# Third attention layer: two heads packed into three 128-row tiles instead of four heads in 82-row tiles

## Chip, cores and metric

The kernel runs on one core of a Trainium2 chip. The metric is the device time of one execution in microseconds, and the median of several runs is what is compared.

## What is computed

The kernel is a whole model of nine layers on a batch of 8 sequences of 164 tokens (36 from an image, 128 from text) with 64 features. The change touches one layer only, the third attention layer. Cut to what matters, its reference is:

```python
q, k, v = heads(x @ Wq + bq), heads(x @ Wk + bk), heads(x @ Wv + bv)   # 8 heads of 64
scores = q @ k^T / 8
penalty = where(int(abs(scores) * 1618) % 9 in (0, 3, 6), 1 / PHI, 1.0)
attn = softmax(scores * penalty)
attn = attn * (sin(C1 * attn) * exp(-attn * attn / PHI) + cos(C2 * attn))
out = (attn @ v) heads joined @ Wo + bo
```

Here x is the layer's normed input, PHI is the golden ratio, and C1 and C2 are constants. The layer's result is added to h.

## The kernel before

The batch is worked in two streams of four sequences. Every layer is a set of four Python generators, one for each engine (tensor, scalar, vector, gpsimd), that emit instructions and yield between them. The lists TURNS say how many pieces of one stream and then of the other each engine emits; the order of the work on each engine is thus written out by hand. For this layer they run nearly all of stream 0's pieces and then nearly all of stream 1's, so the layer is passed twice, one pass after the other. All waits are semaphores that the pieces name.

The function is `attn3` (from L2781). A stream has two groups of two sequences, and a group has `STEPS` = 8 steps, numbered j = 0 to 15 over the stream. A step takes 82 query rows (half a sequence, `TP`) of four heads against all 164 keys. Its tiles are 82 partitions by 4 x 164 = 656 fp32 columns. What a step passes through:

- `queries_keys` and `values` (TensorE) project the inputs. The output projection is folded into the values' weights. VectorE (`queries`) and ScalarE (`keys`, `values`) copy the results out of PSUM.
- `scores(j)`: four matmuls on TensorE, keys of 64 rows in either half of the array, 164 columns streamed each, into two PSUM banks (L2932). Score banks are double-buffered.
- `size(j)` (ScalarE, L3008) takes the scaled magnitude. `floor`, `keep` and `filtering` (VectorE, L3159, L3163, L3170) build the penalised scores `e` in SBUF, and `peaks` (L3178) the negated row maxima.
- `exponentials(j)` (ScalarE, L3034): four activations of 164 columns, one for each head, with the row sums accumulated in `total`.
- `recip` and `diagonal` (VectorE, L3182, L3188): `diagonal` builds four 82 x 82 diagonal matrices out of the identity and the reciprocals (328 columns).
- `turn_scaled(j)` (TensorE, L2895): eight matmuls of 82 x 82 with `e` as stationary and a diagonal as moving operand. They transpose and scale at once; the result, keys by queries, lies in two PSUM banks. For the first group there is one pair of banks (`SCALED`), so the next turning waits for both copies of this one.
- `copy_scaled` and `whole_turns` (ScalarE for the first group, mostly VectorE for the second) read it into `z` and into `frac` rounded to whole turns; `rest` (VectorE, L3206) keeps the fraction of a turn.
- `square` and `damping` (exp), `sines` and `cosines` (ScalarE), `product` (VectorE, L3218, sine times damping), `sum_up` (VectorE, L3224, plus cosine) and the last product on GpSimd (L2852, times z, into `frac`).
- `weigh(j)` (TensorE, L2909): eight matmuls with the values (82 x 64) as stationary operand. `copy_out` (ScalarE, L3067) brings a finished tile to SBUF, `turn_out` (TensorE, L2918, L2921) turns it back and adds the bias, and `add_out` (VectorE, L3153) adds it to h.

On each engine the pieces of neighbouring steps are woven. VectorE runs, in step t of the first part, floor(t), recip(t-2), keep(t), diagonal(t-2), filtering(t), peaks(t) and rest(t-4); queries of the second group come in steps 2 to 5. The first eight steps of the scores are group 0's; scores of group 1 run on through its first 8 score steps while group 0 is finished. I call the parts of a pass: A, score steps 0 to 9 with the turning of group 0; B, score steps 10 to 15, the values and group 0's damping; C, the products of group 0; D, the exponentials' end and turning of group 1; E, its products and the way out.

## Time and profile before

| | us |
|---|---|
| three timed runs | 1203.68, 1196.92, 1195.24 |
| median | 1196.92 |
| span of the profiled execution | 1200.1 |

| engine | busy us | share of the span | instructions |
|---|---|---|---|
| TensorE, matmuls | 924.4 | 77% | 6776 |
| TensorE, weight loads | 599.0 | 50% | 6776 |
| VectorE | 819.8 | 68% | 1790 |
| ScalarE | 500.2 | 42% | 1073 |
| GpSimd | 221.3 | 18% | 214 |

The span runs from the first to the last instruction of the profiled execution; a timed run holds a little more around it. The profiled execution's own time is not listed apart; of the three runs only 1203.68 is above the span, by 3.6 us. Busy shares are means over nine layers with different limits, so a stage has to be read by itself. Times in the rows are microseconds from the span's start; a duration with "xN" covers N instructions that are merged into one row. An instruction's duration reaches about 0.08 us into the next one's on VectorE, so start-to-start distances are used for sums. On TensorE one fp32 matmul leaves two weight loads and two matmul records. PE is TensorE's matmuls, PEld its weight loads, DVE VectorE, ACT ScalarE, POOL GpSimd. PEclk is the mean granted TensorE clock: 1.00 is 2.4 GHz and 0.50 is 1.2 GHz.

### The profile page before, as it was taken

Reading aid. Unit: us, or ns where it says so; the run is one execution under the profiler, and the core shown is the slowest. Engines: PE = TensorE matmul, PEld = TensorE weight load, DVE = VectorE, ACT = ScalarE, POOL = GpSimd, SP = SyncE. Lnnn points to the kernel's source line nnn. Section 1 sums busy time; section 2 is a strip of 40 time slices with the busy share of each in tenths; the row PEclk is TensorE's granted clock in tenths of the full one; section 3 lists DMA queues with packets and bytes.
Section 4 is the critical chain, followed back from the end, with each engine's and each line's share of the span. In section 5 each row is a group of like instructions: output and inputs, shape, how many; then the busy total and the mean of one; then the engine's idle time right before and its main releaser. Section 6 shows DMA issues by size and latency. Waiting matters only on the chain.

```text
span 1200.1 us, 18501 instructions
## 1 busy us (share of the span) xinstructions
PE 924.4 (77%) x6776; PEld 599.0 (50%) x6776; DVE 819.8 (68%) x1790; ACT 500.2 (42%) x1073; POOL 221.3 (18%) x214
## 2 busy tenths in 40 slices
PE   3677678998877888897868788998865568746687
PEld 2233345553846665573446564333634546436565
DVE  7885866656557732954866464666987969988664
ACT  1653642113030234244434212323886738868332
POOL 0450531100000101012424100000005140050400
PEclk7796885779578988988879665999675557655588
DMA  7000000000000000000000000000000000000000
GB/s 233 4 1 1 1 1 1 1 1 0 1 1 2 2 2 1 2 2 2 1 1 1 1 2 1 1 1 1 1 1 1 1 1 1 1 1 1 1 7 6
DMA packets 3004, 8.59 MB, mean 7 GB/s; under 512 B 1593, under 2 KB 1593, under 8 KB 2721
## 3 DMA queue, kind: packets, MB, share of 16 engines
q1 hardware_dynamic: 2914, 7.41, 2.0%
q8 instruction: 54, 0.88, 0.3%
q14 instruction: 36, 0.29, 0.1%
HBM read 7.08 MB, written 0.34 MB: 6 GB/s over the span
## 4 chain that ended last, share of the span: by engine, by line
PE 51%; DVE 24%; ACT 9%; issue 7%; POOL 2%; DVEq 0%; ACTq 0%; POOLq 0%
PE banks L2682 3%; PE banks L1148 3%; PE banks L2895 3%; PE banks L2697 3%; DVE attn_damp L3224 2%; PE banks L770 2%; DVE ffn_maxima L1845 2%; PE banks L1475 2%; PE banks L1267 2%; PE banks L1905 2%; PE banks L1626 2%; PE banks L1781 2%; DVE attn_damp L3218 2%; DVE xn L1085 1%; PE banks L1796 1%
## 5 line engine op out<-in xcount | busy, mean ns | idle before, releaser
L587 POOL TENSOR_TENSOR sums<-sums,neg_half 82x4 f32<-82x4 f32 x44 | 44.7, 1027 | 398.9 <-DVE sums L544 398.9
L2852 POOL TENSOR_TENSOR attn_frac<-attn_damp,attn_z 82x656 f32<-82x656 f32 x32 | 65.3, 2044 | 217.7 <-DVE attn_damp L3224 217.7
L2909 PE MATMUL banks<-attn_frac,attn_vals 82*64 82x82 f32 x512 | 43.6, 350 | 73.5 <-POOL attn_frac L2852 73.4
L2895 PE MATMUL banks<-attn_diag,attn_e 82*82 82x82 f32 x512 | 72.7, 335 | 8.3 <-DVE attn_diag L3188 6.7
L2895 PEld LDWEIGHTS banks<-attn_diag,attn_e 82*82 82x82 f32 x512 | 69.5, 247 | 16.7 <-DVE attn_diag L3188 13.6
L2909 PEld LDWEIGHTS banks<-attn_frac,attn_vals 82*64 82x64 f32 x512 | 36.1, 224 | 82.2 <-issue 56.6
L707 POOL TENSOR_TENSOR mamba_drive<-mamba_spread_b,mamba_dtx 128x328 f32<-128x328 f32 x64 | 56.7, 889 | 60.1 <-ACT mamba_spread_b L861 29.7
L986 DVE TENSOR_TENSOR_SCAN mamba_state<-banks,mamba_drive 128x328 f32<-128x328 f32 x64 | 53.4, 835 | 13.7 <-issue 7.0
L3224 DVE TENSOR_TENSOR attn_damp<-attn_damp,attn_qf 82x656 f32<-82x656 f32 x32 | 59.2, 1860 | 0.0
L770 PE MATMUL banks<-mamba_prod,p_embed 128*128 128x328 f32 x128 | 50.7, 482 | 4.1 <-DVE mamba_y L977 3.6
L3034 ACT ACTIVATE attn_e<-attn_e,attn_peak 82x164 f32<-82x164 f32 x128 | 53.4, 422 | 0.0
L1932 ACT ACTIVATE ffn_probs<-banks 82x984 f32<-82x984 f32 x32 | 30.6, 983 | 50.6 <-PE banks L1796 50.3
L3310 ACT ACT_TABLE_LOAD x27 | 34.6, 1283 | 38.2 <-DVE ffn_z L1194 14.2
L2736 ACT ACTIVATE ffn2b_act<-banks 128x328 f32<-128x328 f32 (+1 forms) x44 | 19.5, 444 | 60.8 <-PE banks L2682 60.8
L1626 PE MATMUL banks<-low,xT 128*82 128x512 f32 x64 | 36.5, 713 | 10.0 <-DVE attn_vals L1715 10.0
L2932 PE MATMUL banks<-attn_kf,attn_qf 64*82 64x164 f32 x256 | 33.9, 395 | 13.5 <-DVE attn_e L3170 11.9
L2755 DVE TENSOR_TENSOR ffn2b_hh<-ffn2b_act,banks 128x328 f32<-128x328 f32 (+1 forms) x44 | 21.7, 495 | 31.3 <-PE banks L2682 20.5
L1475 PE MATMUL banks<-attn_vals,attn_probs 82*82 82x65 f32 x256 | 40.1, 298 | 3.4 <-DVE attn_prod L1550 3.3
L861 ACT ACTIVATE mamba_spread_b<-banks 128x328 f32<-128x328 f32 x64 | 28.3, 443 | 31.4 <-PE banks L742 31.2
L2682 PE MATMUL banks<-ffn2a_x2T,p_rest 64*128 64x328 f32 (+1 forms) x176 | 40.5, 540 | 1.0 <-DVE ffn2b_hh L2755 0.5
L1845 DVE TENSOR_REDUCE ffn_maxima<-banks 82x4 f32<-82x328 f32 x64 | 38.6, 659 | 3.7 <-PE banks L1808 3.2
L2023 POOL TENSOR_TENSOR ffn_ov<-ffn_ov,ffn_nonzero 82x128 f32<-82x128 f32 x32 | 14.6, 474 | 130.8 <-DVE ffn_ov L2202 130.7
(423 smaller groups left out, 2385.4 us busy)
## 6 DMA issues: line engine op xcount, KB each, us to landing
p_rest<-p_rest_dram SPq DMA_DIRECT2D x1, 2476.0 KB
low<-p_low_rest_dram SPq DMA_DIRECT2D x1, 1524.5 KB
patches<-p_patches_dram SPq DMA_DIRECT2D x3, 288.0 KB, 4.0
p_pairs<-p_pairs_dram SPq DMA_DIRECT2D x1, 514.0 KB
p_scan<-p_scan_dram SPq DMA_DIRECT2D x1, 419.5 KB
p_narrow_rest<-p_narrow_rest_dram SPq DMA_DIRECT2D x1, 381.0 KB
h<-p_text_dram SPq DMA_DIRECT2D x2, 164.0 KB
out_dram<-h SPq DMA_DIRECT2D x4, 82.0 KB
```

What stands on the lines that cost most here:

```text
L707: pool.tensor_tensor(drive[:, q % 3, :], spread_b[:, q % 3, :], dtx[:, g, :], ALU.mult).then_inc(drive_ready, 1)
L770: pe.matmul(S[:, 0:COLS], w.ident[:, :], prod[:, q % 3, :], start=(q % QG == 0), stop=(q % QG == QG - 1)).then_inc(y_sum, 1)
L986: dve.tensor_tensor_scan(state[:, q % 3, :], decay_bank(q), drive[:, q % 3, :], 0.0, ALU.mult, ALU.add).then_inc(scanned, 1)
L1475: last = pe.matmul(o, pr[:, t * TP:(t + 1) * TP], vals[:, 2 * b, hd, :], start=True, stop=(t == 0))
L1626: pe.matmul(ps[2 * (i % 3) + c][0:TP, :], xT[:, g, u * TP:(u + 1) * TP], wt[:, :, :].rearrange("p h n -> p (h n)"), start=True, stop=True) ...
L1845: last = dve.tensor_reduce(out, both[:, :, :, (0, TP)[t]:(TP, W3)[t]], X, ALU.max)
L2682: last = pe.matmul(ps[2 * (q % 2) + i][0:CHUNKS2[c], 0:COLS], w.f2_w13[half, 128 * c:128 * c + CHUNKS2[c]], x2T[half, g, :], start=True, s ...
L2852: pool.tensor_tensor(flat(frac, i), flat(damp, i), flat(z, i), ALU.mult).then_inc(a_ready, 1)
L2895: last = pe.matmul(ps[scaled_bank(j) + par][0:TP, (2 * c + t) * TP:(2 * c + t + 1) * TP], e[:, i, par, c, t * TP:(t + 1) * TP], diag[:, j ...
L2909: last = pe.matmul(ps[OTHER + tile % 2][par * D:(par + 1) * D, 0:TP], vals[:, 2 * (tile // 2) + t, hd * D:(hd + 1) * D], frac[:, j % STEPS ...
L3034: last = act.activation(head, head, ACT.Exp, bias=peak[:, i, m:m + 1], accum_out=total[:, i, m:m + 1])
L3224: dve.tensor_tensor(flat(damp, i), flat(damp, i), cosine(j), ALU.add).then_inc(sum_ready, 1)
```

## The change

A step now takes one sequence and two heads (a pair) with all 164 queries of each, 328 rows. They are packed into three tiles of 128 rows, called slots: slot 0 holds the first 128 queries of the first head, slot 1 the same of the second head, and slot 2 the last 64 queries of both, one head in each half. So 28 rows of each head are computed twice and their second copy is not used. A step's tiles are 128 partitions by 3 x 164 = 492 columns. There are still 8 steps a group (2 sequences x 4 pairs), and every piece keeps its place on its engine.

With it go these edits. The scores become five matmuls. The diagonals and their tile go; `even_out` scales `e` in place with three instructions of 164 columns, with the reciprocal as a scalar for each partition. `turn_scaled` becomes four real transposes and two small matmuls against the 64 x 64 identity, and its result fills one PSUM bank instead of two, so turning is double-buffered from the start. In the turned tiles keys are split as the first 100 (`FIRST`) and the last 64 (`REST`), and the values are laid out to match: `vals` for 100 keys, `vals_rest` for 64 keys of both heads of a pair. `weigh` becomes four matmuls with 164 streamed columns. There are four copies out of 164 columns instead of eight of 82. In TURNS the only new numbers are ScalarE's 111 for 115, since it has four pieces less.

```diff
-    step = [2, 2, SEQ]
-    e, z, frac, damp = (sb(n, [TP, STEPS] + step) for n in ("e", "z", "frac", "damp"))
-    diag = sb("diag", [TP, 2, 4, TP])
+    step = [SLOTS, SEQ]
+    e, z, frac, damp = (sb(n, [128, STEPS] + step) for n in ("e", "z", "frac", "damp"))
...
         def turn_scaled(j):
             i = j % STEPS
-            pe.wait_ge(diag_ready, j + 1)
-            if 1 <= j <= STEPS:
-                wait_z(pe, j - 1)
-                pe.wait_ge(turns_ready, j)
-            elif j >= STEPS + 2:
+            out = turned_of(j)
+            pe.wait_ge(even_ready, j + 1)
+            if j >= 2:
                 wait_z(pe, j - 2)
+            if 2 <= j < STEPS + 2:
+                pe.wait_ge(turns_ready, j - 1)
+            wide_rows = flat(e, i)
+            for slot, at in enumerate((0, SEQ + REST, FIRST)):
+                pe.transpose(out[:, slot, 0:FIRST], wide_rows[0:FIRST, at:at + 128], w.ident[0:FIRST, 0:FIRST])
+            pe.transpose(out[:, 0:2, FIRST:SEQ], e[:, i, 2, 0:128], w.ident[:, :])
             for par in range(2):
-                for c in range(2):
-                    for t in range(2):
-                        last = pe.matmul(ps[scaled_bank(j) + par][0:TP, (2 * c + t) * TP:(2 * c + t + 1) * TP],
-                                         e[:, i, par, c, t * TP:(t + 1) * TP], diag[:, j % 2, 2 * par + c, :],
-                                         start=True, stop=True)
+                rows = slice(par * D, (par + 1) * D)
+                last = pe.matmul(out[rows, 2, FIRST:SEQ], e[rows, i, 2, FIRST:SEQ], w.ident2[rows, :], start=True, stop=True)
             last.then_inc(z_ps, 1)
...
         def weigh(j):
...
+            for par in range(2):
+                pe.matmul(out[par * D:(par + 1) * D, 0:SEQ], vals[:, b, (2 * c + par) * D:(2 * c + par + 1) * D],
+                          frac[0:FIRST, j % STEPS, par, :], start=(c == 0), stop=False)
+            for par in range(2):
+                rows = slice(par * D, (par + 1) * D)
+                last = pe.matmul(out[rows, 0:SEQ], vals_rest[rows, b, c, :], frac[rows, j % STEPS, 2, :],
+                                 start=False, stop=(c == PAIRS - 1))
             last.then_inc(used, 1)
...
         def scores(j):
...
+            out = slots_of(j)
+            pe.matmul(out[:, 0, 0:SEQ], qf[0:D, g, c, at:at + 128], kf[0:D, g, c, at:at + SEQ], start=True, stop=True)
+            pe.matmul(out[:, 1, 0:REST], qf[D:128, g, c, at:at + 128], kf[D:128, g, c, at + FIRST:at + SEQ],
+                      start=True, stop=True)
+            pe.matmul(out[:, 1, REST:SEQ], qf[D:128, g, c, at:at + 128], kf[D:128, g, c, at:at + FIRST],
+                      start=True, stop=True)
             for par in range(2):
...
+                rows = slice(par * D, (par + 1) * D)
+                last = pe.matmul(out[rows, 2, 0:SEQ], qf[rows, g, c, at + FIRST:at + SEQ], kf[rows, g, c, at:at + SEQ],
+                                 start=True, stop=True)
             last.then_inc(s_ps, 1)
...
         def values(i):
             act.wait_ge(v_ps, i + 1)
-            act.activation(vals[:, i, :], ps[OTHER + i % 2][0:TP, :], ACT.Copy, scale=1.0 / TURN).then_inc(v_ready, 1)
+            if i % 2 == 0:
+                last = act.activation(vals[:, i // 2, :], ps[OTHER][0:FIRST, :], ACT.Copy, scale=1.0 / TURN)
+            else:
+                last = act.activation(vals_rest[:, i // 2, :, :].rearrange("p c n -> p (c n)"),
+                                      ps[OTHER + 1][:, 0:PAIRS * D], ACT.Copy, scale=1.0 / TURN)
+            last.then_inc(v_ready, 1)
...
-            for m in range(4):
-                head = e[:, i, m // 2, m % 2, :]
+            for m in range(SLOTS):
+                head = e[:, i, m, :]
...
-        def diagonal(j):
+        def even_out(j):
+            i = j % STEPS
             dve.wait_ge(recip_ready, j + 1)
-            if j >= 2:
-                dve.wait_ge(z_ps, j - 1)
-            dve.scalar_tensor_tensor(out=diag[:, j % 2, :, :], in0=w.ident[0:TP, 0:TP].unsqueeze(1).broadcast_to([TP, 4, TP]),
-                                     scalar=TURN, in1=wide(total[:, j % STEPS, :], TP), op0=ALU.mult, op1=ALU.mult
-                                     ).then_inc(diag_ready, 1)
+            for m in range(SLOTS):
+                last = dve.tensor_scalar(e[:, i, m, :], e[:, i, m, :], total[:, i, m:m + 1], TURN, ALU.mult, ALU.mult)
+            last.then_inc(even_ready, 1)
```

VectorE in one settled step of stage A (floor, reciprocal, keep, the scaling, filter, peaks, rest), before:

```order
L3170 SCALAR_TENSOR_TENSOR attn_e<-attn_low,banks 82x656
L3178 TENSOR_REDUCE attn_peak<-attn_e 82x4
L3206 SCALAR_TENSOR_TENSOR attn_frac<-attn_frac,attn_z 82x656
L3159 TENSOR_SCALAR attn_low<-attn_mag 82x656
L3182 RECIPROCAL attn_total<-attn_total 82x4
L3163 SCALAR_TENSOR_TENSOR attn_low<-attn_low,attn_mag 82x656
L3188 SCALAR_TENSOR_TENSOR attn_diag<-p_embed,attn_total 82x328
```

And the same step of the change; only the scaling differs in kind, the rest in shape.

```order
L3190 SCALAR_TENSOR_TENSOR attn_e<-attn_low,banks 128x492
L3195 TENSOR_REDUCE attn_peak<-attn_e 128x3
L3222 SCALAR_TENSOR_TENSOR attn_frac<-attn_frac,attn_z 128x492
L3179 TENSOR_SCALAR attn_low<-attn_mag 128x492
L3199 RECIPROCAL attn_total<-attn_total 128x3
L3183 SCALAR_TENSOR_TENSOR attn_low<-attn_low,attn_mag 128x492
L3205 TENSOR_SCALAR attn_e<-attn_e,attn_total 128x164 x3
```

One row of three instructions has taken the place of the diagonal, and nothing has changed places.

TensorE in two settled steps of stage A, turning (L2895) and scores (L2932), before:

```order
L2895 MATMUL banks<-attn_diag,attn_e 82x82 x8
L2932 MATMUL banks<-attn_kf,attn_qf 82x164 x4
L2895 MATMUL banks<-attn_diag,attn_e 82x82 x8
L2932 MATMUL banks<-attn_kf,attn_qf 82x164 x4
```

And one step of the change, turning (L2908, L2909, L2912) and scores (L2945 to L2952), then the next turning's first rows:

```order
L2908 MATMUL banks<-p_embed,attn_e 128x100 x3
L2909 MATMUL banks<-p_embed,attn_e 128x2x64
L2912 MATMUL banks<-p_rest,attn_e 64x64 x2
L2945 MATMUL banks<-attn_kf,attn_qf 128x164
L2946 MATMUL banks<-attn_kf,attn_qf 128x64
L2948 MATMUL banks<-attn_kf,attn_qf 128x100
L2952 MATMUL banks<-attn_kf,attn_qf 64x164 x2
L2908 MATMUL banks<-p_embed,attn_e 128x100 x3
```

Eight small turning matmuls have become four transposes and two matmuls, and four score matmuls five, three of them with 128 stationary columns; turning and scores alternate as before.

## Rows read from the trace of the kernel before

**Rows 1.** Stages A to D of the second pass: busy us (instructions) by engine, PEclk.
```profile
987.80:1029.00 41.20, 33.91 (x226) 26.35 (x226) 38.16 (x67) 34.36 (x98) 0.00 (x0) 0.70 0.00 1
1029.00:1053.00 24.00, 15.31 (x62) 6.48 (x60) 19.61 (x27) 20.70 (x33) 0.00 (x0) 0.78 0.00 1
1053.00:1074.00 21.00, 8.14 (x96) 6.74 (x96) 20.41 (x16) 13.93 (x26) 13.14 (x7) 0.50 0.00 1
1074.00:1104.90 30.90, 23.64 (x172) 21.93 (x170) 22.95 (x43) 24.40 (x77) 3.27 (x2) 0.50 0.01 1
```

**Rows 2.** VectorE's timeline: floor of steps 0, 2 and 10 of stage A.
```profile
987.85 0.49 DVE L3159 TENSOR_SCALAR attn_low<-attn_mag 82x656 f32<-82x656 f32 x1
...
994.66 0.50 DVE L3159 TENSOR_SCALAR attn_low<-attn_mag 82x656 f32<-82x656 f32 x1 [0.71 <-ACT attn_mag L3008]
...
1029.38 0.49 DVE L3159 TENSOR_SCALAR attn_low<-attn_mag 82x656 f32<-82x656 f32 x1
```

**Rows 3.** VectorE's timeline: one settled step of stage A, number 6.
```profile
1013.14 0.49 DVE L3159 TENSOR_SCALAR attn_low<-attn_mag 82x656 f32<-82x656 f32 x1
1013.55 0.17 DVE L3182 RECIPROCAL attn_total<-attn_total 82x4 f32<-82x4 f32 x1
1013.66 0.84 DVE L3163 SCALAR_TENSOR_TENSOR attn_low<-attn_low,attn_mag 82x656 f32<-82x656 f32 x1
1014.42 0.49 DVE L3188 SCALAR_TENSOR_TENSOR attn_diag<-p_embed,attn_total 82x328 f32<-82x328 f32 x1
1014.84 0.82 DVE L3170 SCALAR_TENSOR_TENSOR attn_e<-attn_low,banks 82x656 f32<-82x656 f32 x1
1015.69 0.83 DVE L3178 TENSOR_REDUCE attn_peak<-attn_e 82x4 f32<-82x656 f32 x1
1016.45 0.83 DVE L3206 SCALAR_TENSOR_TENSOR attn_frac<-attn_frac,attn_z 82x656 f32<-82x656 f32 x1
```

**Rows 4.** TensorE's timeline: four transposes; scores, queries and keys, turning; a 128-column load.
```profile
987.41 0.45 PE L600 MATMUL banks<-p_embed,xn 82*64 82x82 f32 x4
...
998.96 1.39 PE L2932 MATMUL banks<-attn_kf,attn_qf 64*82 64x164 f32 x8
1000.28 2.55 PE L2872 MATMUL banks<-xT,low 128*128 128x328 f32 x4
1002.62 2.31 PE L2895 MATMUL banks<-attn_diag,attn_e 82*82 82x82 f32 x16
...
600.01 3.68 PE L1642 MATMUL banks<-p_rest,attn_dots 128*128 128x64 f32 x32
```

**Rows 5.** Timeline of step 5 of stage C, and GpSimd's closing pair in E.
```profile
1067.47 0.83 DVE L3218 TENSOR_TENSOR attn_damp<-attn_frac,attn_damp 82x656 f32<-82x656 f32 x1
...
1067.62 2.10 POOL L2852 TENSOR_TENSOR attn_frac<-attn_damp,attn_z 82x656 f32<-82x656 f32 x1 [0.78 <-DVE attn_damp L3224]
1068.22 2.21 DVE L3224 TENSOR_TENSOR attn_damp<-attn_damp,attn_qf 82x656 f32<-82x656 f32 x1
...
1125.22 3.62 POOL L2852 TENSOR_TENSOR attn_frac<-attn_damp,attn_z 82x656 f32<-82x656 f32 x2 [0.78 <-DVE attn_damp L3224]
```

**Rows 6.** Groups by line and form: ScalarE's instructions, and VectorE's with a per-partition scalar.
```profile
L3034 ACT ACTIVATE attn_e<-attn_e,attn_peak 82x164 f32<-82x164 f32 x128 | 53.4, 422 | 0.0
...
L3008 ACT ACTIVATE attn_mag<-banks 82x656 f32<-82x656 f32 x32 | 22.6, 707 | 3.2 <-PE banks L2932 3.2
...
L2998 ACT ACTIVATE attn_kf<-banks 128x328 f32<-128x328 f32 x16 | 7.0, 441 | 12.9 <-PE banks L2872 12.6
...
L521 DVE TENSOR_SCALAR low<-low,p_rest 64x256 f32<-64x256 f32 x1 | 0.3, 337 | 0.0
```

**Rows 7.** Timelines at the stage ends: two table loads on ScalarE, VectorE's last add.
```profile
1050.98 1.28 ACT L3310 ACT_TABLE_LOAD   x1
...
1102.82 1.28 ACT L3310 ACT_TABLE_LOAD   x1
...
1132.67 0.42 DVE L3153 TENSOR_TENSOR h<-h,banks 82x256 f32<-82x256 f32 x1 [6.78 <-PE banks L2921]
```

More of the change, by code:

```diff
@@ L2898, in turn_scaled @@
             last.then_inc(z_ps, 1)
         def weigh(j):
-            tile, pair = j // 2, j % 2
-            if pair == 0 and tile >= 2:
-                pe.wait_ge(oT_ready, tile - 1)
+            b, c = j // PAIRS, j % PAIRS
+            if c == 0 and b >= 2:
+                pe.wait_ge(oT_ready, b - 1)
             pe.wait_ge(a_ready, j + 1)
-            for c in range(2):
-                for t in range(2):
-                    for par in range(2):
-                        hd = 2 * (2 * pair + c) + par
-                        last = pe.matmul(ps[OTHER + tile % 2][par * D:(par + 1) * D, 0:TP],
-                                         vals[:, 2 * (tile // 2) + t, hd * D:(hd + 1) * D],
-                                         frac[:, j % STEPS, par, c, t * TP:(t + 1) * TP],
-                                         start=(pair == 0 and c == 0 and t == 0), stop=(pair == 1 and c == 1 and t == 1))
+            out = ps[OTHER + b % 2]
@@ L2913, in weigh @@
             last.then_inc(used, 1)
         def turn_out(first, count, bank):
[L2916 removed]
+            o = ps[bank][0:TP, 0:2 * count * D].rearrange("p (i n) -> p i n", n=D)
             pe.wait_ge(oT_ready, first + 1)
[L2918 to L2921 removed]
+            pe.matmul(o, w.ones_row[:, 0:TP], w.a3_bo[:, :].unsqueeze(1).broadcast_to([1, 2 * count, D]), start=True, stop=False)
@@ L2922, in turn_out @@
+            for i in range(2 * count):
+                pe.wait_ge(oT_ready, first + i // 2 + 1)
+                last = pe.matmul(o[:, i, :], oT[:, first + i // 2, i % 2 * TP:(i % 2 + 1) * TP], w.ident2[:, :],
+                                 start=False, stop=(i == 2 * count - 1))
             last.then_inc(out_ps, 1)
         def scores(j):
-            g, tile, pair = j // STEPS, j // 2, j % 2
+            g, at, c = j // STEPS, j % STEPS // PAIRS * SEQ, j % PAIRS
             if j >= 2:
                 pe.wait_ge(filtered, j - 1)
-            at, keys = (tile % U) * TP, (tile % U) // 2 * SEQ
@@ L2929, in scores @@
-            for par in range(2):
-                rows = slice(64 * par, 64 * par + 64)
-                for c in range(2):
-                    last = pe.matmul(ps[2 * (j % 2) + par][0:TP, c * SEQ:(c + 1) * SEQ],
-                                     qf[rows, g, 2 * pair + c, at:at + TP],
-                                     kf[rows, g, 2 * pair + c, keys:keys + SEQ], start=True, stop=True)
+            out = slots_of(j)
+            pe.matmul(out[:, 0, 0:SEQ], qf[0:D, g, c, at:at + 128], kf[0:D, g, c, at:at + SEQ], start=True, stop=True)
@@ L3131, in scalar @@
             yield
-            if i >= 4 and i % 2 == 0:
-                copy_out(4 + i // 2 - 2)
+            if i == PAIRS + 2:
+                copy_out(2)
                 yield
-        copy_out(NT - 2)
+        copy_out(3)
         yield
-        copy_out(NT - 1)
-        yield
-        layer.leave(act, "scalar", oT_ready, NT)
+        layer.leave(act, "scalar", oT_ready, BATCHES)
         layer.end(act, "scalar")
@@ L3237, in vector @@
             if 2 <= t < STEPS + 2:
-                diagonal(t - 2)
+                even_out(t - 2)
                 yield
@@ L3268, in vector @@
             if i < STEPS:
-                diagonal(STEPS + i)
+                even_out(STEPS + i)
                 yield
```

95 lines of the change are left out of this document (50 added, 45 removed), and 28 rows, old and new, of the table TURNS.

## The prediction

> **What bounds the kernel now.** I read the busy shares by stage first, then the vector engine's timeline through one pass of the layer, then TensorE's, and last the groups by line. The changed layer runs twice, one stream after the other, 144.8 us each from a stream's first floor (987.85) to its last add into h (1132.67) [rows 2, 7]. I use the second pass and double it; the stages of the first have the same lengths.
>
> It has five stages. A, scores with ten softmax steps (987.85 to 1029.38); B, six more score steps (to the sine table load at 1050.98); C, the products of group 0; D, the turning of group 1 (to the load at 1102.82); E, its products and the way out (to 1132.67) [rows 2, 7]. In A VectorE is busy 38.16 of 41.20 us, in C 20.41 of 21.00 [rows 1]. In B ScalarE is, 20.70 of 24.00. In D no engine is full: TensorE has 23.64 of 30.90 and its clock is at 1.2 GHz (0.50). So the price of an elementwise instruction is the price of the layer.
>
> A settled step of A is 4.06 us with no gap: floor 0.41, reciprocal 0.11, keep 0.76, diagonal 0.42, filter 0.85, peaks 0.76, rest 0.75, start to start [rows 3]; four such fill 1013.14 to 1029.38 [rows 2, 3]. In C one step is product, GpSimd multiply and sum behind each other. The product starts at 1067.47 and GpSimd at 1067.62, yet the sum, begun at 1068.22, takes 2.21 us until 1070.43, 0.71 after GpSimd's end at 1069.72 [rows 5]. GpSimd's last pair takes 3.62 us together [rows 5], 1.5 to 1.6 for the one with nobody beside it: the two engines wait for each other, and 2.88 = product 0.75 + GpSimd 1.42 + sum 0.71.
>
> **The change part by part.** Every elementwise tile goes from 82 x 656 to 128 x 492, the steps stay 8 per group. Cost goes by columns: keep (656) against diagonal (328), both two-input forms, give (0.76 - 0.42)/328 = 1.04 ns a column [rows 3], so 492 save 0.17 on each; floor, one input from SBUF, takes 0.49 us for 656 columns [rows 3], about 0.52 ns a column, and saves half, 0.085. On ScalarE 707 ns at 656 and 441 at 328 give 0.81 ns a column [rows 6], so 0.13 less. An exponential stays 422 ns [rows 6], about 0.415 start to start, three a step instead of four.
>
> The diagonal goes, and three one-input instructions of 164 columns with a per-partition scalar come. The nearest row is 337 ns for 256 columns with such a scalar [rows 6]; 92 columns less at 0.52 ns are 0.29, less 0.08 of overlap 0.21, three make 0.63. Bounds: 0.46 if the scalar costs nothing, 0.88 if they run at one column a cycle. I take 0.63, from the only row with such a scalar. So the step becomes 0.325 + 0.11 + 0.59 + 0.63 + 0.68 + 0.585 + 0.58 = 3.50.
> The Trainium skill, "VectorE: DVE Perf Modes", in its section on the errata of SBUF-source operations, warns that each instruction pays a fixed latency, so many small tiles pay it many times: that speaks against three for one. Its table's 58 cycles + columns/2 would make each an estimated 0.15 us, 0.44 for three, and the forecast some 5 us lower; the row at 337 ns bears out the warning, not the figure.
>
> TensorE. An fp32 matmul shows as two records, a transpose as one (four transposes of 82 columns: x4, 0.45 us) [rows 4]. Thirty-two records that load 128 columns and stream 64 take 3.68 us, 0.115 each at the full clock [rows 4]: with short streams the load is the price. At half clock I take twice, 0.22, and 0.11 for 64-column loads. Scores: eight loads of 82 columns took 1.39 [rows 4]; now six of 128 and four of 64, 1.76 + 0.25 = 2.0 (bounds 1.39, since the streamed columns stay 656, and 2.1). Turning: 16 records in 2.31 [rows 4]; now four transposes and two small matmuls, 4 x 0.22 + 4 x 0.11 + 0.2 = 1.5 (bounds 1.1 and 2.3). Weighing took 8.14 us for 96 records, 16 a step, so 1.36 [rows 1]; 16 of 82 columns become 8 of 164, and I leave it. The values are cut otherwise, with as many streamed columns; nothing.
>
> Stage A. The first two steps, 987.85 to 994.66, hang on VectorE and once on table load, exponentials and the next size: 6.81 - 0.60 - 0.55. The next four, 994.66 to 1013.14 (18.48), also carry queries and keys, 2.55 us of TensorE at half clock each [rows 2, 4]. VectorE alone would now need 14.5. But TensorE's row of scores, queries/keys and turning is 2.0 + 2.55 + 1.5 = 6.05 against 6.25 at half clock, hardly less. Laid out behind the third scores (which waits for the second filter), the turning of step 1 ends 9.7 us after 994.66; copy, whole turns, three exponentials and size on ScalarE (2.9) release the fifth floor at 12.65, and the sixth follows 3.9 later: 16.55, so 1.9 less (bounds 0 and 4.0). The last four go from 16.24 to 4 x 3.55 (turning and scores, 3.5 to 3.6 at half clock, now stand just beside VectorE's 3.50): 2.0 less. A saves 5.05.
>
> Stage B. Before it hung on VectorE for two steps, then on ScalarE. Two steps save 0.78 each; then on ScalarE some 18 instructions of 656 columns and eight value copies (every second now half as wide) give 2.4 + 0.9, and 0.7 goes back for the slower scores. B saves 4.2 of 21.6 (bounds 2 and 5).
>
> Stage C, up to the sixth sum at 1070.43. One sine and one sine-cosine pair save 0.13 + 0.27, two unhindered VectorE instructions 0.34. A contended step becomes 0.585 + 1.07 + 0.54 = 2.19 (GpSimd by columns; bound 1.42 if it does not shrink, 2.54); five save 0.69 each. C saves 4.2.
>
> Stage D, 32.39 us from 1070.43 to 1102.82. Counted from that sum: the next sum ends at 2.2, the last at 2.8, GpSimd's two multiplies at 5.3 with one evening piece between them, weighing 6.8. ScalarE's copy-out waits for that, as before, and holds the third exponentials: 8.45; copy of z 0.5, exponentials 1.25: 10.2. Then VectorE leads: three steps of 2.82 (reciprocal, whole turns, three evening pieces, copy, square, rest), two of 2.24, one of 1.5, a copy, and ScalarE's last square and exponential: 26.7. TensorE's 1.5 a step stays behind that, though its 2.31 led the first four steps here before. D saves 5.7.
>
> Stage E: as C with six contended steps, 0.13 + 0.27 + 0.34 + 4.14; GpSimd's closing pair 0.8 less; weighing and the way out unchanged (the last batch now has two small matmuls behind its copy instead of one, 0.2, within the rounding). E saves 5.7.
>
> Sum: 5.05 + 4.2 + 4.2 + 5.7 + 5.7 = 24.9 a pass, 49.7 for both. The profiled span is 1200.1; the only timed run above it, 1203.68, leaves 3.6 around it. Taken from the median of the three, 1196.92, this gives 1147.
>
> **The rivals.** *TensorE hides.* If loads in the two row halves run beside each other, and the clock is high where queries and keys stand, the middle of A becomes VectorE's 14.5 and the rest 3.50: 2.1 + 0.2 + 0.7 more a pass, 1141. For it: in before the clock was high in half of that stretch. Against: 0.70 over A [rows 1].
>
> *TensorE cold.* Its shorter turning leaves more idle time. If it stays at 1.2 GHz through the middle of A and the values of B, four steps of 6.05 end 23.5 after 994.66 instead of 16.55, and the values lose some 3: 10 a pass, 1167. For it: C and D stand at 0.50; against: A and B did not, at 0.70 and 0.78 [rows 1].
>
> *One port, slow GpSimd.* Evening at 0.88 in 13 steps on the path costs 3.3 a pass, a multiply that does not shrink 0.35 x 13 = 4.6: 1163. Against: floor's 0.49 shows the fast form, and GpSimd has nothing but columns to do.
>
> *Exposed loads, slower than before.* If each load of the new full-height stationary tiles waits for the stream before it, scores are 6 x 0.22 + 4 x 0.11 + 656 streamed columns twice at about 1.8 ns = 4.1, turning 2.6: 6.7 in a step whose VectorE part is 3.5, and 10.1 with queries and keys, forecast at 4.1. That adds 4 x 3.2 + 4 x 6.0 + 2 in B + 4 in D = 43 a pass, so 18 over before, 1232. It decides from 2 us a score step. Against it: the 0.115 us of the row above is less than load and stream in turn (0.115 for the load alone).
> The Trainium skill's "TensorE: Matmul & The Clock Gate", in the part on row and column tiling, has this rule: a weight load overlaps running matmuls only when the row groups differ. By it the result is this rival's 1232; the row with 128 x 128 loads in one row group speaks against it.
>
> **How the numbers follow.** My forecast 0.58, TensorE hides 0.14, cold 0.13, one port 0.08, exposed loads 0.03; 0.04 for two of the bad ones together, 1185 and a little either way. About 1% is what a measurement can tell from no change, 12 us. Faster: 0.58 + 0.14 + 0.13 + 0.08 = 0.93; same 0.04; slower 0.03. The range runs from 1130 (TensorE hides, evening at 0.46 in 13 steps, B at its bound: 1135, and 5 for a wrong size in C or D) to 1172 (cold, and 5 for the same).
>
> **What would show it.** Right: settled steps of A of 3.5 to 3.6 us with evening pieces of 0.29; a product step of 2.2 and a sum of about 1.6 instead of 2.21; D some 26.7 from the sixth sum to the load; turning near 1.5 us at half clock and scores near 2.0. Wrong: gaps on VectorE before floor in the settled steps (TensorE bounds), evening pieces of 0.37 and more, a GpSimd multiply near 2 us, or a pass that loses less than 15 us.

## The result, and the profile of the changed kernel

The changed kernel takes **1148.92 us** (median of three, 1146.81 to 1149.45) against 1196.92: ratio 0.961, 95% interval 0.956 to 0.967. The forecast was 1147. On another chip, with five rounds, it came to 1149.88 and 0.965 (0.962 to 0.968). The profiled execution's span fell from 1200.1 to 1147.7, 52.4 us; the layer's two passes give 24.5 and 24.9 of that, and 3.0 lie outside the two passes, in code that is the same.

By stages of the second pass (T0, T2, T6, T10 are VectorE's floors of those steps; the ends are table loads, the sixth sum's end, the last add):

| stage | before | after | saved | forecast |
|---|---|---|---|---|
| A, T0 to T2 | 6.81 | 5.81 | 1.0 | 1.15 |
| A, T2 to T6 | 18.48 | 14.60 | 3.9 | 1.9 |
| A, T6 to T10 | 16.24 | 14.11 | 2.1 | 2.0 |
| B, T10 to the load | 21.60 | 18.77 | 2.8 | 4.2 |
| C, to the sixth sum | 19.45 | 15.25 | 4.2 | 4.2 |
| D, to the next load | 32.39 | 26.81 | 5.6 | 5.7 |
| E, to the last add | 29.85 | 24.61 | 5.2 | 5.7 |
| pass | 144.82 | 119.96 | 24.9 | 24.9 |

So the sum agrees, and three of its terms do not: the middle of A saved twice as much as forecast, B a third less, E a little less.

The same stages of the second pass after, to be laid beside [rows 1], with E as a fifth row. The edges here are those of the table; the last three stages of [rows 1] begin or end 2.0 to 3.6 us behind them.

```profile
962.20:996.70 34.50, 27.04 (x188) 17.29 (x189) 33.15 (x83) 28.16 (x83) 0.00 (x0) 0.84 0.00 1
996.70:1015.50 18.80, 15.26 (x74) 6.75 (x72) 15.41 (x27) 14.76 (x30) 0.00 (x0) 0.75 0.01 2
1015.50:1030.70 15.20, 6.68 (x36) 2.67 (x36) 12.86 (x14) 10.42 (x17) 7.83 (x5) 0.64 0.00 1
1030.70:1057.50 26.80, 18.69 (x106) 10.84 (x102) 22.79 (x62) 20.55 (x65) 4.35 (x3) 0.50 0.00 1
1057.50:1082.10 24.60, 14.75 (x74) 6.29 (x74) 16.37 (x18) 11.48 (x20) 12.27 (x8) 0.50 0.00 1
```

VectorE still fills A (33.15 of 34.50), and C behind the wait for its first product (12.86 of 15.20, where that wait is 1.99). What differs in kind is the granted clock of A: 0.84 with 188 records on TensorE, and it was 0.70 with 226 [rows 1]. In the first pass it is 0.73, and 0.70 before. TensorE's busy time (27.04 us, 33.91 before) is no measure of its work here, since the same four records take 1.37 us at one clock level and 2.55 at the other (rows below).

Step 7 of A (settled, as the rows of step 6 before), VectorE's timeline, to be laid beside [rows 3]:

```profile
986.11 0.41 DVE L3179 TENSOR_SCALAR attn_low<-attn_mag 128x492 f32<-128x492 f32 x1
986.44 0.17 DVE L3199 RECIPROCAL attn_total<-attn_total 128x3 f32<-128x3 f32 x1
986.56 0.67 DVE L3183 SCALAR_TENSOR_TENSOR attn_low<-attn_low,attn_mag 128x492 f32<-128x492 f32 x1
987.14 0.73 DVE L3205 TENSOR_SCALAR attn_e<-attn_e,attn_total 128x164 f32<-128x164 f32 x3
987.79 0.66 DVE L3190 SCALAR_TENSOR_TENSOR attn_e<-attn_low,banks 128x492 f32<-128x492 f32 x1
988.48 0.67 DVE L3195 TENSOR_REDUCE attn_peak<-attn_e 128x3 f32<-128x492 f32 x1
989.07 0.66 DVE L3222 SCALAR_TENSOR_TENSOR attn_frac<-attn_frac,attn_z 128x492 f32<-128x492 f32 x1
989.64 0.41 DVE L3179 TENSOR_SCALAR attn_low<-attn_mag 128x492 f32<-128x492 f32 x1
```

3.53 us, 3.50 forecast. The three evening instructions share one row; from its start to the filter's there are 0.65 us, and 0.63 was the term. By the table in the Trainium skill's "VectorE: DVE Perf Modes", in the section on the errata of SBUF-source operations, it would have been an estimated 0.44; the measurement decides, and what it bears out is that section's warning on small tiles, not its figure.

One step of C on VectorE and GpSimd, from the timeline of all engines, to be laid beside [rows 5]:

```profile
1026.26 0.66 DVE L3234 TENSOR_TENSOR attn_damp<-attn_frac,attn_damp 128x492 f32<-128x492 f32 x1
...
1026.42 1.59 POOL L2858 TENSOR_TENSOR attn_frac<-attn_damp,attn_z 128x492 f32<-128x492 f32 x1 [0.61 <-DVE attn_damp L3240]
...
1026.84 1.69 DVE L3240 TENSOR_TENSOR attn_damp<-attn_damp,attn_qf 128x492 f32<-128x492 f32 x1
...
1028.46 0.66 DVE L3234 TENSOR_TENSOR attn_damp<-attn_frac,attn_damp 128x492 f32<-128x492 f32 x1
```

The step is 2.20 (product to product), forecast 2.19; a sum takes 1.69 where one with GpSimd idle takes 0.66. It ends at 1028.53, 0.52 behind the end of GpSimd's multiply (1028.01).

The stage ends [rows 7], ScalarE's two table loads and then VectorE's last add:

```profile
1015.47 1.28 ACT L3326 ACT_TABLE_LOAD   x1
...
1057.53 1.28 ACT L3326 ACT_TABLE_LOAD   x1
```

ScalarE's second load comes 26.8 us behind the sixth sum (1029.04 + 1.68).

```profile
1082.14 0.42 DVE L3173 TENSOR_TENSOR h<-h,banks 82x256 f32<-82x256 f32 x1 [6.59 <-PE banks L2936]
```

The last add waits 6.59 us for the way out; it waited 6.78 before.

TensorE in a step of A at half clock, turning and then scores, to be laid beside [rows 4]:

```profile
991.46 0.76 PE L2908 MATMUL banks<-p_embed,attn_e 100*128 100x100 f32 x3 [0.30 <-DVE attn_e L3205]
992.01 0.42 PE L2909 MATMUL banks<-p_embed,attn_e 128*128 128x128 f32 x1
992.36 0.48 PE L2912 MATMUL banks<-p_rest,attn_e 64*64 64x64 f32 x4
...
996.30 0.64 PE L2945 MATMUL banks<-attn_kf,attn_qf 64*128 64x164 f32 x1
996.31 0.68 PE L2946 MATMUL banks<-attn_kf,attn_qf 64*128 64x64 f32 x2
996.74 0.48 PE L2945 MATMUL banks<-attn_kf,attn_qf 64*128 64x164 f32 x1
996.79 0.69 PE L2948 MATMUL banks<-attn_kf,attn_qf 64*128 64x100 f32 x2
997.41 0.81 PE L2952 MATMUL banks<-attn_kf,attn_qf 64*64 64x164 f32 x4
```

Turning is 1.38 us from its first row to the end of its last (forecast 1.5), scores 1.92 (forecast 2.0). By the rule in the Trainium skill's "TensorE: Matmul & The Clock Gate", in the part on row and column tiling, the four transposes, which all use the same row groups, would have loaded with nothing beside them and the rival's 2.6 would stand there; these rows do not show that.

In B, the size of step 13 and the first value copy on ScalarE's timeline:

```profile
1003.70 0.58 ACT L3032 ACTIVATE attn_mag<-banks 128x492 f32<-128x492 f32 x1 [0.21 <-PE banks L2952]
1005.64 0.60 ACT L3022 ACTIVATE attn_vals<-banks 100x512 f32<-100x512 f32 x1 [1.36 <-PE banks L2890]
```

ScalarE waits 1.36 us for the first values. On TensorE's timeline they take 2.03, at half clock:

```profile
1003.58 2.03 PE L2890 MATMUL banks<-low,xT 128*100 128x512 f32 x2
```

### The profile page after: what moved, and what is told of

The parts are those of the page before. It is cut to its first block, busy times and chain, and to the rows that moved or that the text cites. A ratio compares the mean times of both kernels' runs of the same rounds, so it can differ in the third digit from the quotient of the medians.

```text
span 1147.7 us, 17593 instructions
## 1 busy us (share of the span) xinstructions
PE 898.7 (78%) x6344; PEld 542.5 (47%) x6344; DVE 779.0 (68%) x1854; ACT 459.9 (40%) x1001; POOL 205.1 (18%) x214
## 4 chain that ended last, share of the span: by engine, by line
PE 51%; DVE 26%; ACT 9%; issue 6%; POOL 2%; DVEq 0%; ACTq 0%; POOLq 0%
PE banks L1148 3%; PE banks L2682 3%; PE banks L2697 3%; DVE attn_damp L3240 2%; PE banks L1475 2%; DVE ffn_maxima L1845 2%; PE banks L770 2%; PE banks L1267 2%; PE banks L1905 2%; PE banks L1626 2%; PE banks L1781 2%; DVE xn L1085 1%; DVE attn_e L3205 1%; ACT L3326 1%; DVE attn_frac L3222 1%
## 5 line engine op out<-in xcount | busy, mean ns | idle before, releaser
L2858 POOL TENSOR_TENSOR attn_frac<-attn_damp,attn_z 128x492 f32<-128x492 f32 x32 | 48.9, 1533 | 184.3 <-DVE attn_damp L3240 184.3
L2922 PE MATMUL banks<-attn_frac,attn_vals 100*64 100x164 f32 x128 | 26.1, 506 | 45.7 <-POOL attn_frac L2858 45.7
L3240 DVE TENSOR_TENSOR attn_damp<-attn_damp,attn_qf 128x492 f32<-128x492 f32 x32 | 45.5, 1431 | 0.0
L1626 PE MATMUL banks<-low,xT 128*82 128x512 f32 x64 | 34.9, 681 | 10.2 <-DVE attn_vals L1715 10.2
L3056 ACT ACTIVATE attn_e<-attn_e,attn_peak 128x164 f32<-128x164 f32 x96 | 40.1, 425 | 0.0
L2922 PEld LDWEIGHTS banks<-attn_frac,attn_vals 100*64 100x64 f32 x128 | 9.6, 204 | 61.1 <-issue 32.0
L1475 PEld LDWEIGHTS banks<-attn_vals,attn_probs 82*82 82x82 f32 x256 | 36.0, 221 | 4.4 <-issue 3.8
L2697 PE MATMUL banks<-ffn2b_hh,p_rest 128*64 128x328 f32 (+1 forms) x88 | 35.5, 494 | 2.9 <-DVE ffn2b_hh L2763 2.7
L748 PE MATMUL banks<-mamba_bc_parts,p_narrow_scan 96*128 96x328 bf16 x64 | 21.8, 341 | 20.2 <-DVE mamba_prod L995 17.6
```

The source lines that it names most:

```text
L1475: last = pe.matmul(o, pr[:, t * TP:(t + 1) * TP], vals[:, 2 * b, hd, :], start=True, stop=(t == 0))
L1626: pe.matmul(ps[2 * (i % 3) + c][0:TP, :], xT[:, g, u * TP:(u + 1) * TP], wt[:, :, :].rearrange("p h n -> p (h n)"), start=True, stop=True) ...
L2697: pe.matmul(S[g * D:(g + 1) * D, 0:COLS], w.f2_w2T[0:CHUNKS2[c], c, :], hh[0:CHUNKS2[c], q % 4, :], start=(c == 0), stop=(c == NC - 1)).th ...
L2858: pool.tensor_tensor(flat(frac, i), flat(damp, i), flat(z, i), ALU.mult).then_inc(a_ready, 1)
L3240: dve.tensor_tensor(flat(damp, i), flat(damp, i), cosine(j), ALU.add).then_inc(sum_ready, 1)
```

## The experiments

Each kernel was measured beside the kernel before on the same chip, and its ratio is to that. "A pass" is T0 to the last add.

**Columns alone: the kernel before on three quarters of its columns.** One quarter of each step's tile is left out, and TensorE keeps its records. The edit, in short:

```diff
+    KEPT = 3 * TP
...
     def flat(t, j):
-        return t[:, j, :, :, :].rearrange("p a c n -> p (a c n)")
+        return t[:, j, :, :, :].rearrange("p a c n -> p a (c n)")[:, :, 0:KEPT]
...
-            for m in range(4):
+            for m in range(3):
```

> The kernel before with every elementwise instruction of this layer on 492 of its 656 columns and three exponentials instead of four; TensorE's instructions stay 82 rows high and as many as before (where the fourth quarter would be read they read the third). A quarter of the layer's columns is left out, so only the time counts. Theory, the columns of VectorE, GpSimd and ScalarE carry the change: C loses 4.2, E 5.5, B 3, D some 3.5 (TensorE's 2.3 us of turning leads its first steps), A 1.1 in the first two steps, 1.5 in the next four and little in the last four, where scores and turning at half clock are 1.40 + 2.50 = 3.9 a step: 18.5 to 19 us a pass, 1160. Rival, TensorE's shorter turning is what gained: C and E may lose as much, but A and D lose under 2 together and the whole under 12 a pass, above 1173.

Measured: 1156.01 us, ratio 0.962 (0.956 to 0.967), as low as the changed kernel's 0.961. A pass is 120.9 and 121.1 us, 23.9 less. C 15.26, E 24.14 and D 29.19 are near what the theory said (4.2, 5.7 and 3.2 less). B, at 19.7, lost 1.9 and not 3; A lost 8.6 and 9.1, where the theory's terms add up to some 3: its middle took 13.29 in both passes, at a granted clock of 1.00. The middle and the last four steps of A in this kernel, as windows:

```profile
972.42:985.71 13.29, 12.50 (x111) 9.41 (x109) 13.15 (x30) 12.19 (x40) 0.00 (x0) 1.00 0.00 0
985.71:999.66 13.95, 12.46 (x79) 10.65 (x80) 12.85 (x30) 9.89 (x30) 0.00 (x0) 0.55 0.01 1
```

And in the kernel before:

```profile
994.66:1013.14 18.48, 17.10 (x111) 12.57 (x109) 16.48 (x30) 14.83 (x47) 0.00 (x0) 0.73 0.00 0
1013.14:1029.38 16.24, 13.63 (x87) 11.80 (x88) 16.10 (x30) 14.04 (x38) 0.00 (x0) 0.55 0.01 2
```

TensorE issues the same 111 and 79 to 87 records; they took 12.50 us instead of 17.10 in the middle. So the rival falls: with TensorE's matmuls as they were, fewer columns on the elementwise engines give 23.9 of the 24.5 to 24.9 us a pass. Part of A's share will have come by way of the clock, which rose in its middle from 0.73 to 1.00; this run does not tell the two apart. What the new tiles do beyond that nearly cancels: the changed kernel's D is 2.4 shorter than here and its B 0.9 (turning and every second copy of values are shorter there; the shares were not taken apart), its A 2.0 longer (in each of the eight steps that even, 0.65 for a diagonal of 0.32) and its E 0.5 longer (the weighing, see below).

**More turning.** The three 100-column transposes are issued twice:

```diff
-            for slot, at in enumerate((0, SEQ + REST, FIRST)):
-                pe.transpose(out[:, slot, 0:FIRST], wide_rows[0:FIRST, at:at + 128], w.ident[0:FIRST, 0:FIRST])
+            for again in range(2):
+                for slot, at in enumerate((0, SEQ + REST, FIRST)):
+                    pe.transpose(out[:, slot, 0:FIRST], wide_rows[0:FIRST, at:at + 128], w.ident[0:FIRST, 0:FIRST])
```

> The changed kernel with the three 100-column transposes of each turning issued twice: 0.55 us more of TensorE at half clock, so that scores and turning are 1.92 + 1.93 = 3.85 a step, as long as the 3.9 before the change. Theory, VectorE leads and TensorE stands just beside it: the last four steps of A go from 3.53 to 3.85 where the clock is 1.2 GHz, the rest is hidden: 1.3 to 2.5 us a pass, 1152 to 1154. Rival one, TensorE is hidden altogether: steps stay 3.53, 1149. Rival two, TensorE's shorter turning is the source of the gain: A and D give back 0.55 in each of 16 steps, some 9 a pass, 1166.

Measured: 1152.1, ratio 0.960 (0.955 to 0.966); the passes are 120.4 and 120.3 us (120.35 and 119.96 in the changed kernel). T6 to T10 stays 14.12, so the theory's price in A was wrong and rival one holds there; only D grew, by 0.36. That 1152.1 lies in the theory's 1152 to 1154 is luck. TensorE's own rows in those steps:

```profile
986.29 1.26 PE L2909 MATMUL banks<-p_embed,attn_e 100*128 100x100 f32 x6 [0.70 <-DVE attn_e L3206]
987.35 0.42 PE L2910 MATMUL banks<-p_embed,attn_e 128*128 128x128 f32 x1
987.70 0.48 PE L2913 MATMUL banks<-p_rest,attn_e 64*64 64x64 f32 x4
...
989.96 1.26 PE L2909 MATMUL banks<-p_embed,attn_e 100*128 100x100 f32 x6
...
993.62 1.09 PE L2909 MATMUL banks<-p_embed,attn_e 100*128 100x100 f32 x5
```

From the second row on turning starts 3.66 us apart with no wait: TensorE is full and falls 0.13 a step behind VectorE's 3.53, and in three steps that backlog never reaches a floor. The estimate of 3.85 was a fifth of a microsecond too long. TensorE thus had 0.3 to 0.4 us of room in the settled steps, no more (it waits 0.30 for evening in the changed kernel's rows above).

**One bank for the turned tiles of group 0,** with the waits that go with it:

```diff
+    def turn_bank(j):
+        return SCALED + (j % 2 if j >= STEPS else 0)
...
-            if j >= 2:
+            if 1 <= j <= STEPS:
+                wait_z(pe, j - 1)
+                pe.wait_ge(turns_ready, j)
+            elif j >= STEPS + 2:
                 wait_z(pe, j - 2)
-            if 2 <= j < STEPS + 2:
-                pe.wait_ge(turns_ready, j - 1)
```

> The changed kernel with the turned tiles of group 0 in one bank, with the waits of the kernel before (the turning of a step waits until the step before has been copied and its whole turns taken), group 1 in two banks as it was. Theory, the copies end some 2 us before the next evening does, so nothing waits: T2 to T6 of A stays at 14.6 to 14.9, 1149. Rival, the second bank is why the middle of A came out at 14.6 and not at the forecast 16.55: T2 to T6 goes back to 16 or more, 1.5 to 2 a pass, 1152 to 1153.

Measured: 1149.15, ratio 0.957 (0.952 to 0.962); T2 to T6 14.59 and 14.82. The second bank gave nothing there, and the rival falls. In the first pass B took 20.10, 1.3 more than in the changed kernel, at a granted clock of 0.63 (0.77 there) and with as much busy time on VectorE and ScalarE: the clock has a price in B too.

**The clock in the middle of A: the kernel before, kept warm.**

```diff
             scores(t + 1)
+            if t == 0:
+                for again in range(3):
+                    pe.matmul(ps[SCALED][:, 0:COLS], w.a3_Wq[:, 0:2, :].rearrange("p h k -> p (h k)"),
+                              xT[:, 0, :], start=True, stop=True)
             yield
```

> The kernel before with three matmuls that nobody reads (128 x 128 loads, 328 columns, some 2 us at the full clock) on TensorE behind the second scores, where it stood idle for 2.2 us ahead of the middle of A. Theory, that middle hung on TensorE at half clock: if the granted clock then stays at 2.4 GHz from the third floor to the seventh, the 18.4 us come down to VectorE's own, 16.5 to 16.8, which is the 1.6 to 1.9 by which the forecast for the changed kernel's middle was too long; the whole 1193. Rival, VectorE and ScalarE set it: clock 1.00 there and the stretch still 18 us or more. If the clock falls all the same, the run says nothing on either.

Measured: 1197.76, ratio 1.003 (0.999 to 1.007). The stretch itself, T2 to T6:

```profile
988.30:1004.66 16.36, 13.57 (x108) 10.22 (x108) 16.22 (x30) 14.85 (x47) 0.00 (x0) 0.90 0.00 1
```

With the clock at 0.90 the middle is 16.36 instead of 18.48 [rows 2, 3], in both passes, and VectorE is busy 16.22 of it. Part of that is a later start, since the extra matmuls hold the third floor back by 0.8 to 0.9 us: from the first floor to the seventh it is 24.05 and 24.21 us instead of 25.29 and 25.40. So the theory holds for the stretch, and the higher clock gave between 1.2 and 2.1 us, with more work on TensorE. The whole gained nothing: in the first pass B took 23.3, 1.7 more, at a clock of 0.66 (0.78 before), and two passes together come out only 0.7 shorter.

**The last product on VectorE,** in the changed kernel:

```diff
 def gpsimd(pool):
-            pool.wait_ge(sum_ready, j + 1)
-            pool.tensor_tensor(flat(frac, i), flat(damp, i), flat(z, i), ALU.mult).then_inc(a_ready, 1)
             yield
...
 def vector(dve):
+        def last(j):
+            i = j % STEPS
+            dve.wait_ge(sum_ready, j + 1)
+            dve.tensor_tensor(flat(frac, i), flat(damp, i), flat(z, i), ALU.mult).then_inc(a_ready, 1)
...
                 product(i)
                 yield
+            if i >= 2:
+                last(i - 2)
             if i >= 1:
                 sum_up(i - 1)
                 yield
+        last(STEPS - 1)
```

> The changed kernel with the last product of each step moved from GpSimd to VectorE (order on VectorE: product, last product of two steps back, sum). Theory, the two engines wait for each other: the 1.69 us of a contended sum is 0.54 of work and a wait for GpSimd's multiply, so a step becomes three two-input instructions, 3 x 0.58 = 1.75 instead of 2.19; eleven or so contended steps save 0.44 each, and the closing pairs (GpSimd 2.77 us behind the last sums) bring the weighing and the copy-out forward by some 2 us in D and 1 in E: 8 us a pass, 1133. Rival, GpSimd works beside VectorE and VectorE's 14.56 busy us of 15.00 in C are its own work: 0.58 more a step, 2.78, 13 steps on the path, 7.5 a pass, 1164.

Measured: 1136.5, ratio 0.948 (0.942 to 0.953). (The same is done for group 1.) A pass is 113.6 to 114.0 us, 6.4 less where 8 were expected: C 13.00, D 25.85, E 21.43. A step on VectorE:

```profile
1013.68 0.67 DVE L3238 TENSOR_TENSOR attn_damp<-attn_damp,attn_qf 128x492 f32<-128x492 f32 x1
1014.26 0.66 DVE L3232 TENSOR_TENSOR attn_damp<-attn_frac,attn_damp 128x492 f32<-128x492 f32 x1
1014.84 0.66 DVE L3243 TENSOR_TENSOR attn_frac<-attn_damp,attn_z 128x492 f32<-128x492 f32 x1
1015.42 0.66 DVE L3238 TENSOR_TENSOR attn_damp<-attn_damp,attn_qf 128x492 f32<-128x492 f32 x1
```

Three rows of 0.66, 1.74 from sum to sum, where 2.20 stood with GpSimd's help. The theory's step is met, the rival's 2.78 is not; D gave 1.0 instead of 2, since the copy-out of the weighing still holds the third exponentials there (ScalarE waits 1.41 us for it, 2.35 in the changed kernel). The Trainium skill's "SBUF — State Buffer", under "Who interferes with whom", says that a VectorE instruction with two SBUF inputs contends with a GpSimd instruction that reads SBUF, and that this contention is an exclusive lock; the sum's 1.69 beside GpSimd and 0.66 without it agree.

**The same in the kernel before.**

> The kernel before with the last product moved from GpSimd to VectorE, in the order of the experiment on the changed kernel. Theory, the engines wait for each other there too, at 656 columns: a contended step of 2.88 becomes 3 x 0.75 = 2.25, C goes from 19.45 to 16.3, E from 29.85 to about 25.5, D loses 1: 8.5 us a pass, 1180. That leaves some 43 us between this kernel and the changed one with the same move (1136.5), so GpSimd's shrinking tile is 5 of the 48 and the rest is VectorE's and ScalarE's. Rival, with 656 columns VectorE has no room for it: 0.75 more in 13 steps, 1216.

Measured: 1178.19 (median of four, 1171.63 to 1193.47, the profiled one being the longest), ratio 0.986 (0.979 to 0.992); C 16.32, D 30.33, E 24.90, a pass 134.6 to 134.7, 10.2 less. The step is 2.26, sum to sum:

```profile
1059.25 0.83 DVE L3222 TENSOR_TENSOR attn_damp<-attn_damp,attn_qf 82x656 f32<-82x656 f32 x1
1060.00 0.83 DVE L3216 TENSOR_TENSOR attn_damp<-attn_frac,attn_damp 82x656 f32<-82x656 f32 x1
1060.75 0.83 DVE L3227 TENSOR_TENSOR attn_frac<-attn_damp,attn_z 82x656 f32<-82x656 f32 x1
1061.50 0.83 DVE L3222 TENSOR_TENSOR attn_damp<-attn_damp,attn_qf 82x656 f32<-82x656 f32 x1
```

(This execution came 12 us later to the layer than the one of before; its stages are used, not its span.) Without GpSimd the change is worth 134.7 - 113.8 = 20.9 a pass instead of 24.7: 3.8 us a pass of its gain, 7.6 in all and not the 5 expected, went with GpSimd's shrinking tile, and the rest with VectorE, ScalarE and the small net of the new matmuls.

**All moves together.** Beside the last product on VectorE: evening as one two-input instruction, B's dampings ahead of the value copies, D's copy-out and first copy of z behind the fourth exponentials with evening ahead of whole turns, and the bias matmul of each way out split off, the last one ahead of the last weighings.

```diff
+        bias_out(BATCHES // 2, 2)
         for i in range(STEPS):
             weigh(STEPS + i)
...
-            values(i)
-            yield
             if i < STEPS - 4:
                 first_damping(4 + i)
                 yield
+            values(i)
+            yield
...
-            if i == 1:
+            if i == 3:
                 copy_out(1)
                 yield
-            if 2 <= i < STEPS + 2 and act_copies(STEPS + i - 2):
+                copy_scaled(STEPS)
+                yield
+            if 3 <= i < STEPS + 2 and act_copies(STEPS + i - 2):
...
-            for m in range(SLOTS):
-                last = dve.tensor_scalar(e[:, i, m, :], e[:, i, m, :], total[:, i, m:m + 1], TURN, ALU.mult, ALU.mult)
-            last.then_inc(even_ready, 1)
+            dve.scalar_tensor_tensor(out=e[:, i, :, :], in0=e[:, i, :, :], scalar=TURN, in1=wide(total[:, i, :], SEQ),
+                                     op0=ALU.mult, op1=ALU.mult).then_inc(even_ready, 1)
```

> The changed kernel with the last product on VectorE and four more edits, each in a stage of its own: evening as one two-input instruction of 492 columns (A: 0.585 for 0.645, 0.6 less over ten steps); in B ScalarE's dampings ahead of its value copies, so that its 1.36 us wait for the first values is filled (18.75 to 17.6); in D the copy-out and the copy of z behind the fourth exponentials, and evening ahead of whole turns (25.85 to 23.9); the bias matmul of the last way out ahead of the last weighings (E 21.43 to 20.4). Theory, each of these waits stands alone on the path: 4 to 4.5 us a pass, 1128. Rival, the next wait takes each one's place (TensorE's banks of values in B, the weighing in D): under 1 a pass, 1135. For the miss in B: if it was ScalarE's wait for the first values at half clock, B comes to about 17.4, the forecast.

Measured: 1126.04, ratio 0.946 (0.940 to 0.952). The settled step is 3.47, B 17.7 and 17.9 (ScalarE's wait for the first values is 0.22), C 13.0, D 24.5, E 20.4: each edit gave about what its stage was to give, A 0.5 of 0.6 and D 1.4 of 2. The passes are 111.5 and 109.8, and the difference between them is the middle of A. Both, first pass and second, T2 to T6:

```profile
834.62:850.73 16.11, 16.11 (x92) 10.45 (x88) 14.39 (x31) 12.16 (x40) 0.00 (x0) 0.72 0.00 1
955.31:969.66 14.35, 12.44 (x88) 7.48 (x86) 14.21 (x31) 12.82 (x41) 0.00 (x0) 1.00 0.00 1
```

The same instructions take 16.11 us at a clock of 0.72 and 14.35 at 1.00, and in the first pass TensorE is busy 16.11 of 16.11. Its queries and keys there, at half clock and at the full one:

```profile
840.42 2.55 PE L2876 MATMUL banks<-xT,low 128*128 128x328 f32 x4
...
844.90 1.37 PE L2876 MATMUL banks<-xT,low 128*128 128x328 f32 x4
```

VectorE's waits in the same stretch:

```profile
841.92 0.50 DVE L3174 TENSOR_SCALAR attn_qf<-banks 128x328 f32<-128x328 f32 x1 [1.03 <-PE banks L2876]
...
846.85 0.42 DVE L3183 TENSOR_SCALAR attn_low<-attn_mag 128x492 f32<-128x492 f32 x1 [0.55 <-ACT attn_mag L3034]
```

And ScalarE's copy of a turned tile between them:

```profile
843.97 0.58 ACT L3040 ACTIVATE attn_z<-banks 128x492 f32<-128x492 f32 x1 [0.52 <-PE banks L2910]
```

VectorE waits 1.03 for those queries and 0.55 for a size, which stands on ScalarE behind that copy, and the copy waited 0.52 for the turning; in the second pass neither of VectorE's waits is there.

**Side by side on one chip, five rounds.**

> The changed kernel itself, beside the two versions that came out faster, on one chip. Expected from its passes of 120 us: 1149, ratio 0.960 to 0.963. The middle of A is the stretch that may differ between executions: 14.6 us where the granted clock is 1.00 there, up to 16.1 where it is near 0.72.

> The changed kernel with the last product on VectorE, again. If the waiting of the two engines on each other is worth 6.4 us a pass, 13 us under the changed kernel on the same chip, 1136, ratio to it 0.989. Rival, the earlier difference lay between chips: under 4 us.

> The version with all the moves, again. From its stages (B 17.8, D 24.5, E 20.4, A less 0.5 where the clock is high): 8 to 10 us under the version before it, 1126 to 1128. Rival, the middle of A falls to the half clock in both passes (16.1 instead of 14.4) and takes 3 us of it back: 1130.

Measured, with the kernel before at 1191.86: the changed kernel 1149.88 (ratio 0.965, 0.962 to 0.968), with the last product on VectorE 1136.23 (0.953, 0.949 to 0.956), with all moves 1130.98 (0.948, 0.945 to 0.952). So the last product is worth 13.7 us, as expected. The four other edits come to 5.3 here, with overlapping intervals: their stages are 8.2 shorter over both passes (109.7 against 113.8 each), but this execution reached the layer 8.8 us later (first floor 841.19 against 832.35), in layers that are alike in both. Up to there TensorE was busy 681.34 us with the 4995 records that took 668.06 in the other, at a granted clock of 0.80 and not 0.81, and the other engines were busy alike; why the clock differed was not tried. The 1130.98 is the rival's number and not its mechanism: the middle of A took 14.34 and 14.35 in this execution, at 0.90 and 1.00.

## Why the prediction held in its sum, and where it did not

- **Elementwise instructions priced by columns** (C, D, the settled steps of A): 4.2, 5.6 and 2.1 against 4.2, 5.7 and 2.0. The columns alone, on the old tiles, gave C's whole gain, 3.2 of D's 5.6, and 23.9 us a pass of 24.5 to 24.9, so this is shown, and not only agreed with. D's path came as laid out, too: VectorE takes over 10.3 us behind the sixth sum (1041.02), forecast 10.2.
- **Contended step, product + GpSimd + sum = 2.19:** 2.20. Taking GpSimd away left 3 x 0.58, so it is shown that GpSimd beside VectorE costs the rest. That VectorE's sum waits for GpSimd, and is not merely slowed, rests on its ending 0.52 behind GpSimd's multiply.
- **The middle of A, "16.55, so 1.9 less": this step failed.** It took TensorE's row of scores, queries/keys and turning at 1.2 GHz through the whole stretch, 6.05 us a round. The clock was not that. The stretch in the first and the second pass:

```profile
838.68:853.53 14.85, 14.62 (x88) 9.36 (x86) 14.63 (x38) 12.19 (x40) 0.00 (x0) 0.77 0.01 1
967.99:982.59 14.60, 12.43 (x88) 7.47 (x86) 14.46 (x39) 12.83 (x41) 0.00 (x0) 1.00 0.00 1
```

In the kernel before the stretch stood at 0.50 only from 994.66 to 1003.00, and at 0.83 and 1.00 behind that. The round was too long as well: the single durations were nearly right (1.92, 2.55 and 1.38 against 2.0, 2.55 and 1.5), but they overlap. At half clock a round takes 5.45 from start to start (queries and keys at 834.97 and 840.42 in the version with all moves). So even the first pass, at 0.53 to 0.54 from 838.70 to 846.00, took only 14.85. Where the clock stayed at 0.50 longer, to about 843 of a stretch from 834.62, the stretch took 16.11 and hung on TensorE as the forecast had laid it out: the fifth floor came 12.2 us behind the third (forecast 12.65) and the next one 3.9 later. The kernel before paid for its clock as well: 1.2 to 2.1 us came back in the run that kept it warm. The rival "TensorE hides" was right on this stretch (14.5), and B shows nothing of the 0.7 that it adds there.
- **B, "saves 4.2": mis-sized by 1.4.** ScalarE's work fell from 18.51 to 14.72, 3.8, a little more than the 3.3 counted for it; its idle time rose from 3.1 to 4.05. The forecast added 1.56 of VectorE's first two steps to ScalarE's gain, as if they stood in a row, and put 0.7 against the slower TensorE. Filling the one wait for the first values brought B to 17.7 and 17.9, near the forecast's 17.4.
- **E, "saves 5.7": 5.2.** The weighing was left at 1.36; it is 1.49 a step (0.82 and 0.81, overlapping by 0.14). From the end of GpSimd's closing pair (1075.05 + 2.77) to the last add it is now 4.32 us, where it was 3.83 [rows 5, 7], since TensorE is still weighing the step before. With the old matmuls and fewer columns it is 3.84, and E 24.14 against a forecast of 24.15: the 0.5 is the weighing's. The way out is as long as before (1.14 and 1.38).
- **Evening at 0.63, turning at 1.5, scores at 2.0:** 0.65, 1.38, 1.92.

The errors of A on one side and of B and E on the other cancel, and that a pass came out at 24.9 as forecast is luck to that extent. With A's middle taken at the full clock and the other terms as they were, the forecast would have been 1143.

## What to carry to other kernels

Where VectorE fills a stage, count its columns first: here fuller partitions shortened the elementwise instructions of ScalarE and GpSimd as well, and the rearranged matmuls mattered little where TensorE's row stayed below the new step. Price TensorE at both of its clock levels before taking one from the old trace: the same stretch was granted 0.72 to 1.00 here. And an engine that helps beside VectorE is worth testing by taking it away: here the product on GpSimd cost VectorE 1.04 us a step (2.20 less two instructions of 0.58), and 0.58 on VectorE itself.
